# Sparse attention: the first head's near gaps made by VectorE, and row maxima given out earlier

**Profiler page.** How to read it: one execution, slowest core, us unless ns; L and a number is a source line. 1 busy time by engine, 2 the same in 40 slices (tenths; PEclk the granted TensorE clock), 3 DMA queues, 4 the chain that set the end, 5 groups by cost and what they waited for, 6 DMA issues and landing times. The chain is left out here.

```text
span 6347.3 us, 82473 instructions
## 1 busy us (share of the span) xinstructions
PE 3890.8 (61%) x20996; PEld 1967.7 (31%) x20996; DVE 4357.8 (69%) x16193; ACT 3127.9 (49%) x5068; POOL 1837.1 (29%) x999
## 2 busy tenths in 40 slices
PE   6488885665365536654355565566525655665999
PEld 5344442232133213322133233223312332232444
DVE  2222227887798779878887898789868987886000
ACT  1011115775377536755475677567626765774000
POOL 0000003442244224423243444244314433442000
PEclk8788885665556555655566556556655665565999
DMA  2311110000000000000000000000000000001211
GB/s 94 117 41 40 40 38 5 3 4 16 2 4 4 17 2 4 3 17 3 2 4 16 4 4 4 17 4 4 12 6 4 4 12 8 4 4 72 73 67 60
DMA packets 84895, 133.13 MB, mean 21 GB/s; under 512 B 24748, under 2 KB 63296, under 8 KB 79713
## 3 DMA queue, kind: packets, MB, share of 16 engines
q1 hardware_dynamic: 53478, 80.75, 3.7%
q10 hardware_dynamic: 30876, 46.65, 2.0%
HBM read 82.53 MB, written 44.83 MB: 20 GB/s over the span
## 5 line engine op out<-in xcount | busy, mean ns | idle before, releaser
L852 POOL TENSOR_TENSOR near<-side,gap 128x512 f32<-128x512 fp8e4 (+14 forms) x480 | 1244.2, 2600 | 2124.7 <-DVE cand L1111 1052.1
L997 ACT ACTIVATE junk<-gap,thr 128x512 fp8e4<-128x512 f32 (+14 forms) x960 | 1202.0, 1252 | 228.2 <-DVE thr L1096 184.3
L882 PE MATMUL at_ps_s<-at_kt,at_qt 32*128 32x512 f32 (+3 forms) x2560 | 1004.9, 920 | 401.3 <-DVE gap L1062 360.6
L1197 DVE SCALAR_TENSOR_TENSOR prob<-gap,cut,prob 128x512 f32<-128x512 f32 (+14 forms) x480 | 1093.7, 2331 | 106.4 <-DVE flag L1160 84.7
L914 PE MATMUL at_ps_o<-pt,v_sb 128*32 128x128 f32 x8704 | 601.0, 360 | 662.1 <-ACT pt L981 654.4
L902 PE MATMUL at_ps_t<-at_id_sb,prob 128*128 128x128 f32 x4352 | 957.6, 372 | 0.0
L1111 DVE MAX8 cand<-near 128x8 f32<-128x128 f32 (+20 forms) x5280 | 931.9, 253 | 6.6 <-issue 1.6
L1062 DVE TENSOR_SCALAR_CACHE_REDUCE gap<-at_ps_s 128x1024 f32<-128x1024 f32 (+7 forms) x768 | 670.8, 910 | 347.8 <-PE at_ps_s L889 235.0
L841 POOL TENSOR_SCALAR gap<-gap,row_max 128x1792 f32<-128x1792 f32 (+15 forms) x512 | 592.1, 1173 | 914.0 <-DVE row_max L1068 509.1
L997 ACT ACTIVATE side<-gap,thr 128x512 fp8e4<-128x512 f32 (+14 forms) x480 | 600.4, 1251 | 481.3 <-DVE thr L1101 469.0
L902 PEld LDWEIGHTS at_ps_t<-at_id_sb,prob 128*128 128x128 f32 x4352 | 679.5, 190 | 266.1 <-issue 234.8
(11 more groups left out here) (164 smaller groups left out, 3987.9 us busy)
## 6 DMA issues: line engine op xcount, KB each, us to landing
qk_d<-qk SPq DMA_DIRECT2D x16, 1024.0 KB, 3.9
xin<-x SPq DMA_DIRECT2D x16, 512.0 KB, 3.9
xt_d<-xt ACTq DMA_DIRECT2D x16, 512.0 KB, 2.7
h_xt<-xt_d ACTq DMA_DIRECT2D x4, 2048.0 KB, 13.9
w_sb<-wqk SPq DMA_DIRECT2D x8, 1024.0 KB, 6.6
at_kt<-qk_d SPq DMA_DIRECT2D x8, 1024.0 KB, 5.1
at_qt<-qk_d SPq DMA_DIRECT2D x128, 64.0 KB, 1.9
at_d<-ot ACTq DMA_DIRECT2D x128, 64.0 KB, 1.6
```

Source lines behind the costliest of these rows:

```text
L852: nc.gpsimd.tensor_tensor(near[:, r % 2, 0:n], side[:, r, 0:n], gap_of(s, r, n), ALU.mult).then_inc(near_ready, 1)
L882: mm = pe.matmul(ps_s[:, ch % 2, k:k + w], qt[rows, s % 4], kt[rows, k0 + k:k0 + k + w], start=True, stop=not diagonal, skip_group_check=True)
L997: nc.scalar.activation(signs, gap_of(s, r, N), ACT.Sign, bias=thr[:, s % 3, r:r + 1], scale=-ODD, accum_out=sums[:, s % 2, n, r:r + 1], sa ...
L1197: V.scalar_tensor_tensor(prob_of(s, r, N), gap_of(s, r, N), cut[:, s % 2, r:r + 1], prob_of(s, r, N), ALU.is_le, ALU.mult, accum_out=den[: ...
```

**Old kernel.**

| what | us |
|---|---|
| time, median of 3 runs (lowest, highest) | 6355.47 (6354.22, 6358.25) |
| profiled execution: its own time, its span | 6349.3, 6347.3 |
| VectorE busy | 4357.8 (69%) |
| TensorE matmul busy | 3890.8 (61%) |
| ScalarE busy | 3127.9 (49%) |
| GpSimd busy | 1837.1 (29%) |
| GpSimd near products (line 852), 480 | 1244.2 busy |
| GpSimd gaps (line 841), 512 | 592.1 busy |
| VectorE idle ahead of score reads (line 1062) | 347.8 |

**Task.**

```python
q, k, v = xn @ Wq.T, xn @ Wk.T, xn @ Wv.T          # 32 query heads, 8 key heads, 32 wide, rope on q and k
draft = einsum('bhqd,bhkd->bhqk', qr, kr) + causal
_, idx = top_k(draft, 205)                         # per row and head
scores = draft / sqrt(32) + mask(idx)              # all but the kept ones are masked out
out = softmax(scores) @ v @ Wo.T
return x + out + ffn(xn)
```

**Change tried.** VectorE makes `near` of head 0 itself at the start of `candidates`, from gaps and threshold; GpSimd makes heads 1 to 3 and begins head 1 once head 0's product is there. The row maxima move from `first_guess` to `take_max`, which is called as soon as the last scores of the batch are read.

```diff
@@ gpsimd, pick_near
                     pool.wait_ge(probed, PRIMED + 3 * R * m + 2 * R + r + 1)
                     pool.sem_inc(pool_turns)
+                    if r == 1:
+                        pool.wait_ge(near_ready, PRIMED + R * m + 1)
+                        pool.sem_inc(pool_turns)
@@ gpsimd, loop
                     if k < NB and plan.search[k]:
-                        for r in range(2):
-                            pick_near(k, r)
+                        pick_near(k, 1)
@@ vector
-                def first_guess(s):
+                def take_max(s):
+                    dve.wait_ge(gap_ready, PRIMED + R * NB * g + (R * (s - 1) if s >= 2 else 0))
                     dve.wait_ge(scores_read, PRIMED + CH * g + plan.chunk0[s + 1])
                     (row_max from part_max)
                     last.then_inc(max_ready, 1)
+
+                def first_guess(s):
                     dve.wait_ge(max_ready, PRIMED + NB * g + s + 1)
@@ vector, candidates
                     N = plan.keys[s]
+                    if r == 0:
+                        w = gap_of(s, 0, N)
+                        dve.wait_ge(thr_ready[2], PRIMED + SE * g + plan.search0[s] + 1)
+                        dve.wait_ge(near_read, PRIMED + R * (SE * g + plan.search0[s]))
+                        dve.sem_inc(near_turns)
+                        V.scalar_tensor_tensor(near[:, 0, 0:N], w, thr[:, s % 3, 0:1], w, ALU.is_le, ALU.mult).then_inc(near_ready, 1)
                     between(2)
@@ vector, loop
                 for piece in pieces(0):
                     read_scores(0, piece)
+                take_max(0)
                 first_guess(0)
...
                         def between(reads):
+                            more = bool(ahead)
                             some(reads)
+                            if more and not ahead:
+                                take_max(k + 1)
                             if old:
                                 normalize(old.pop())
...
-                        some(8)
+                        assert not ahead
                         if k + 1 < NB:
                             first_guess(k + 1)
...
                         some(8)
+                        if k + 1 < NB:
+                            take_max(k + 1)
                         if here:
                             better_guess(k, 1)
```

**Outcome.** Run time went down by 3.9%.

The changed kernel takes 6104.16 us (median of 4 runs, 6096.26 to 6116.83) against 6354.85 us before: ratio 0.9608, 95% interval 0.959 to 0.9627, 251 us less. The profiled execution took 6096.26 us, with a span of 6094.2 us (6347.3 before). The attention part, from VectorE's first read of scores to its last output, took 4883.5 us before and 4641.1 us after, 242 us less, at a granted TensorE clock of 0.59 in both; what runs ahead of it and behind it took 1463.8 and 1453.1 us.

What follows compares the result with a forecast made beforehand. VectorE was taken to bound the attention part. 460 us saved in `keep` less 170 us added gave 290, plus 30 from early maxima 320; after the 45% discount, 175 us off 6355 gave 6180 us, range 6080 to 6290.

Steps and rivals of the forecast that it cites:

- the new pass: Head 0's product on VectorE after `keep`: predicted to add about 1.4 us per batch, 170 us in all.
- the loss in `keep`: VectorE's masking passes beside GpSimd's products: predicted to lose 3.8 us in each of 120 searching batches, some 460 us.
- heads 1 to 3 would not stretch score reads and maxima searches: GpSimd's products of heads 1 to 3 were to run beside VectorE's score reads and maxima searches without stretching them.
- the early row maxima: GpSimd's gap passes move ahead of `settle`, giving back 65 us; half was counted as gained, about 30 us.
- the subtraction of `first_guess`: In wide batches, gap passes meet this small operation, which can wait up to 1.5 us; half of the 65 us discounted.
- the discount: In wide batches VectorE would wait for scores or third probes at the tail: 45% of the 320 us gain lost.
- The other side: ScalarE and TensorE already set the tail, gains become waits, added 170 us partly remain: about 6400 us; slower given 0.04.

**Why the time fell, and where the prediction was right and wrong.**

**The main cause.** GpSimd's products of heads 0 and 1 used to run while VectorE masked the exponentials in `keep`, and held passes off for the rest of the running product. Of the 480 passes 211 were stretched, by 2.1 us in the mean, where a product that nothing disturbs takes 2.25 us; each of the 211 overlapped a GpSimd instruction, and none of the 480 did after the change. With them gone `keep` fell from 1093.7 to 652.5 us, the new pass for head 0 costs 170.2 us, and the net 271 us arrives in full: with the product's move alone, without the earlier row maxima, the kernel took 6078.8 us against 6354.8 us, and its attention part 272 us less. Two products of the same size put back beside `keep`, of no use to anything, brought `keep` back to 1095.2 us and the time from 6104.2 to 6565.5 us. In the Trainium skill, "SBUF — State Buffer", section "Who interferes with whom", a VectorE instruction with two SBUF inputs and a GpSimd instruction that reads SBUF exclude each other, and whoever issues first keeps the other out for the whole instruction. The traces agree: a masking pass over 768 keys took 2.80 us when it met a product, and 1.02 us in all four heads once none was there.

**Right: the size of the loss and of the new pass.** The prediction put the loss in `keep` at 460 us, from free passes of 1.01 and 1.28 us against a mean of 2.37 us; it was 441 us, since that mean was of a stretch, and over the whole span it was 2.33 us. The new pass was put at 1.4 us, 170 us in all; it took 1.418 us and 170.2 us. That heads 1 to 3 would not stretch score reads and maxima searches held too: the maxima searches took 253 ns in the mean before and 252 ns after, the score reads 910 and 909 ns.

**Wrong: the early row maxima.** They were to bring 30 us, half of what `settle`, the step that fixes the cut, loses to GpSimd's gap passes (four a batch, which turn scores into gaps below the row maximum). `settle` did get its losses back, 107 us rather than 65, as both of its first operations had been held off (60 and 47 us) and the prediction counted one. But the same gap passes now meet the small operations that set the first threshold (`first_guess`, 46 us lost) and move it (`better_guess`, 51 us), and the row maxima (10 us). VectorE also waits more for ScalarE's second probes, 25 us, and 13 us ahead of the row maxima. Alone, the early maxima made the kernel 35 us slower (6389.8 against 6354.8 us); on top of the moved product they cost 25 us (6104.2 against 6078.8 us). The prediction had looked for the collision only in the subtraction of `first_guess`, in wide batches; there it does come, up to 1.8 us long, and costs 46 us where some 35 were set aside. The 51 us in `better_guess`, the 10 us of the row maxima and the 38 us of waits had no term. Where the next batch is narrow the scores are read early and the gap passes land on `better_guess`. Timeline of the changed kernel, GpSimd first:

```profile
3195.61 2.69 POOL L855 TENSOR_TENSOR near<-side,gap 128x1408 f32<-128x1408 fp8e4 x1 [3.30 <-DVE cand L1122]
3198.28 3.99 POOL L841 TENSOR_SCALAR gap<-gap,row_max 128x896 f32<-128x896 f32 x4
```

and VectorE in the same stretch:

```profile
3197.47 0.85 DVE L1086 TENSOR_SCALAR miss<-sums 128x4 f32<-128x4 f32 x1
...
3198.36 0.94 DVE L1087 TENSOR_TENSOR upd<-miss,guess 128x4 f32<-128x4 f32 x1
...
3199.34 0.96 DVE L1101 TENSOR_TENSOR thr<-thr,upd 128x4 f32<-128x4 f32 x1
```

Each gap pass lasts 3.99 / 4 = 1.0 us. Three operations on four numbers, 0.16 us each when free, end in turn with GpSimd's product (3198.30), its first gap pass (3199.3) and its second (3200.3). Only the second and third of them are new: the first met the product in the kernel before as well, and all 240 of its kind took 52.9 us before and 52.5 us after. Why the second probes are waited for longer was not tried by itself; the later threshold delays them and the shorter `settle` brings VectorE to them sooner, which is argued from the order of the work.

**Wrong: 45% of the gain lost.** The prediction held that TensorE's blocks and ScalarE's third probes fill the tail of a batch, so that a shorter `keep` would turn into waits, and put the time at 6180 us. (It kept 45% of 320 us, about 145, as lost; the 175 us that it calls lost is what its sum lets arrive.) It ended 76 us lower. Nothing of the 271 us was lost, since TensorE had slack in that tail: it waited 851.8 us for VectorE's inverted sums, which follow `keep`, 4.3 us in each batch without the bit-by-bit search, and `keep` shrank by 441 / 120 = 3.7 us. In the widest batches, where the loss was feared, it waited 6.2 to 8.3 us and `keep` shrank by 5.8 to 7.1 us. After the change 0.9 us of it is left in the mean. VectorE's wait for scores, where a late TensorE would show, stayed at 347.2 us (347.8 before), and its wait ahead of the maxima searches, where late third probes would show, at 6.1 us (6.6 before). The wait for the inverted sums stands on the page of before; it says that the tail was VectorE's, and the discount had no such row behind it. Without the discount, and with the maxima at zero, the same sum gives 6355 - 290 = 6065 us; the move alone measured 6079 us.

**Partly luck: the total.** 6104 us lies within the stated 6080 to 6290 us, but two steps missed in opposite directions: the discount took away some 145 us that were not lost, and the early maxima were credited with 30 us and cost 25. The product's move alone, the part that was understood best, ended at 6078.8 us, just under the range.

**The other side** that was feared, about 6400 us by a tail set by ScalarE and TensorE, did not come for the same reason.

**What the prediction did not see** is that the product need not change its engine. With all four products left on GpSimd and only held back until `keep` was over, the kernel took 5962.9 us, 141 us less than the change and 116 us less than with the move alone: two score reads hide most of head 0's product, and VectorE waits 81 us for it instead of working 170 us.

**What to carry to other kernels.**

When one form of instruction has a mean far above its free passes, look at what GpSimd runs at those moments, and first try to move that in time, with a wait, before moving it to the busier engine; here the wait was worth 392 us and the move 276 us. Then check the slack behind it: the row in which the next engine waits for the shortened one told here how much of a gain can arrive (4.3 us a batch, against 3.7 us gained). Starting GpSimd's work earlier was no gain by itself, as it only changed which VectorE operations it held off, and a chain of short ones lost nearly a whole GpSimd instruction for each.

**What the runs showed of the hardware.**

- The hold works in both directions. A product on GpSimd took 2600 ns in the mean before and 2247 ns in the change, and 2248 ns for all four heads when they were kept away from `keep`. One single case from the kernel before, a product over 1024 keys that began 0.17 us after a `keep` pass of 1.01 us and took 2.72 us, where the product ahead of it had taken 2.01 us:

```profile
3562.82 2.72 POOL L852 TENSOR_TENSOR near<-side,gap 128x1024 f32<-128x1024 fp8e4 x1 [0.91 <-ACT side L997]
```

- What a held operation loses is about the rest of GpSimd's running instruction, and its own size does not lower that: operations on four numbers per partition took 0.94 and 0.96 us beside gap passes of 1.0 us and 0.16 us without, and a masking pass over 768 keys lost 1.8 us to a product of 2.0 us.
- Operations with a single tensor input can be held too: the `TENSOR_SCALAR` on four numbers at the start of `settle` took 564 ns in the mean while gap passes ran there, and 170 ns without.
- Maxima searches and reads of scores out of PSUM run beside GpSimd at their own speed. The maxima searches took 252 to 253 ns in the mean in every run. The score reads took 910 ns in the mean before, with two products beside them, and 910 ns with all four products started there; one over 1024 keys takes 1.22 us with and without a GpSimd instruction beside it.
